# Order of work ahead of attention in a fused two-layer block: Pool's splits, value products, and eight unread products

### What is the reference?

```python
x = x + _L0_attn_ref(_layernorm(x), ...)   # gated recurrence over time
x = x + _L0_ffn_ref(_layernorm(x), ...)    # 16 routed experts
x = x + _L1_attn_ref(_layernorm(x), ...)   # h = gelu(h @ A.T + Bu_t), y = h @ C.T, then a LayerNorm
x = x + _L1_ffn_ref(_layernorm(x), ...)    # attention, then 8 gelu experts
...
# the attention inside _L1_ffn_ref
Q = (hs @ q_w + q_b).reshape(B, S, H, HD).transpose(0, 2, 1, 3)
K = (hs @ k_w + k_b).reshape(B, S, H, KPH).transpose(0, 2, 1, 3)
V = (hs @ v_w + v_b).reshape(B, S, H, KPH).transpose(0, 2, 1, 3)
scores = jnp.einsum('bhsk,bhtk->bhst', Q[..., :KPH], K) / math.sqrt(KPH)
attn = jax.nn.softmax(scores, axis=-1)
ao = jnp.einsum('bhst,bhtv->bhsv', attn, V)
```

### Which lines change?

- Pool, at the start of the attention block, waits until VectorE's six split copies are done, and only then does its two memsets and its own splits of chunks 2 and 3.
- The value products are made by chunk. Those of chunks 0 and 2 stand ahead of the turning of chunk 1, those of chunks 1 and 3 stand at the end. Their results lie in banks 0 and 2 instead of 0 and 1.
- Behind the recurrence's last eight matmul instructions TensorE makes eight products of 128x128 by 128x512 in fp32 into bank 7, which nobody reads.

```diff
                 mm = nc.tensor.matmul(ps[1][:, P * q:P * q + P], hp, wABC[:, 2, :], start=True, stop=True)
             mm.then_inc(y_ps, 1)
+            for _ in range(8):
+                idle_product()
...
         @block.gpsimd
         def _(pool):
+            pool.wait_ge(split, PARTS * NC // B)
             nc.gpsimd.memset(vs[:], 1.0).then_inc(vs_done, 1)
...
+            def values_in(q):
+                c = CHUNKS[q]
+                for i in range(4 * c, 4 * c + 4):
+                    nc.tensor.matmul(ps[2 * (i // TB)][:, LAT * (i % TB):LAT * (i % TB) + LAT], xT[:, P * i:P * i + P], wv[:],
+                                     start=True, stop=True).then_inc(v_ps, 1)
+
             turn(0)
             turn(1)
             pe.wait_ge(ld_c, ATT_LOADS)
             q_and_k(0)
             q_and_k(1)
+            values_in(0)
+            values_in(1)
             for q in (2, 3):
                 turn(q)
                 q_and_k(q)
-            for i in range(NT):
-                nc.tensor.matmul(ps[i // 8][:, LAT * (i % 8):LAT * (i % 8) + LAT], xT[:, P * i:P * i + P], wv[:],
-                                 start=True, stop=True).then_inc(v_ps, 1)
+            values_in(2)
+            values_in(3)
             pe.wait_ge(qk_done, NC)
...
-                                        ps[b][:].rearrange("p (s g e) -> p s g e", s=TB, g=NHG),
+                                        ps[2 * b][:].rearrange("p (s g e) -> p s g e", s=TB, g=NHG),
```

### Where does the old version spend its time?

One profiled execution on the slowest core, in us unless ns is written; L12 is line 12 of the kernel. 1 busy time (PEld: TensorE's weight loads), 2 busy tenths in 40 slices (PEclk: granted clock), 3 DMA queues, 4 the chain that ended last, 5 costly groups with the idle time before them and its releaser, 6 DMA issues. The chain is left out here.

```text
span 1363.0 us, 32713 instructions
## 1 busy us (share of the span) xinstructions
PE 1298.1 (95%) x12191; PEld 837.9 (61%) x12191; DVE 872.6 (64%) x2833; ACT 770.4 (57%) x3885; POOL 78.2 (6%) x130
## 2 busy tenths in 40 slices
PE   5798989999999999999999999799999999999998
PEld 3575658888788887888866666423333223236776
DVE  5896895555455554555544442799999999923333
ACT  3101215555555555555555555369899998984442
POOL 0361000000000000000000000310000000000000
PEclk9898989999999999999999999899999999998999
DMA  2001120001000000000000000000000000000001
GB/s 55 0 1 36 38 65 19 25 19 54 13 25 19 25 25 13 20 25 25 2 2 2 2 2 2 25 14 12 2 1 2 1 2 2 1 2 9 15 23 32
DMA packets 20024, 22.40 MB, mean 16 GB/s; under 512 B 4248, under 2 KB 18144, under 8 KB 19872
## 3 DMA queue, kind: packets, MB, share of 16 engines
q1 hardware_dynamic: 19040, 19.61, 5.0%
q10 hardware_dynamic: 832, 0.79, 0.2%
HBM read 18.55 MB, written 1.05 MB: 14 GB/s over the span
## 5 line engine op out<-in xcount | busy, mean ns | idle before, releaser
L803 PE MATMUL banks<-c_fill,c_A 128*128 128x320 f16 (+1 forms) x1760 | 422.3, 282 | 0.0
L1011 DVE TENSOR_TENSOR c_h<-c_hall,c_h 128x2 f16<-128x2 f32 x1024 | 164.2, 160 | 321.3 <-ACT c_hall L778 321.3
L776 ACT ACTIVATE c_h<-banks 128x2 f16<-128x2 f32 x1024 | 176.4, 172 | 278.1 <-PE banks L850 273.7
L1529 DVE TENSOR_REDUCE d_mx<-banks 128x2 f32<-128x1024 f32 x256 | 296.2, 1215 | 9.3 <-PE banks L1415 7.4
L1272 ACT ACTIVATE d_ex<-banks 128x512 f32<-128x512 f32 x512 | 270.7, 604 | 21.1 <-PE banks L1442 15.6
L853 PE MATMUL banks<-c_h,c_A 128*128 128x2 f16 x1024 | 181.6, 177 | 0.0
L818 PE MATMUL banks<-xT,wt 128*128 128x128 f32 x768 | 179.1, 315 | 0.0
L845 PE MATMUL banks<-c_h,c_A 128*128 128x2 f16 x1024 | 178.5, 174 | 0.0
L778 ACT ACTIVATE c_hall<-banks 128x2 f32<-128x2 f32 x1024 | 177.3, 173 | 0.0
L1455 PE MATMUL banks<-d_ex,d_vs 128*32 128x256 f32 x2048 | 163.2, 391 | 10.2 <-ACT d_ot L1278 10.1
L780 ACT ACTIVATE c_hq<-banks 128x2 f16<-128x2 f32 x1023 | 171.2, 167 | 0.0
(11 more groups left out here) (251 smaller groups left out, 1690.3 us busy)
## 6 DMA issues: line engine op xcount, KB each, us to landing
wt<-in_moe SPq DMA_DIRECT2D x64, 192.0 KB, 2.4
e_wt<-in_moe SPq DMA_DIRECT2D x8, 256.0 KB, 2.7
d_rows<-d_part SPq DMA_DIRECT2D x96, 8.0 KB
x<-in_x SPq DMA_DIRECT2D x4, 256.0 KB, 4.7
out_dram<-x SPq DMA_DIRECT2D x4, 256.0 KB, 2.3
d_sel<-in_sel SPq DMA_DIRECT2D x1, 768.0 KB, 5.8
wo_rep<-in_WoT ACTq DMA_DIRECT2D x8, 64.0 KB, 4.5
b_wsh<-in_moe SPq DMA_DIRECT2D x2, 192.0 KB, 3.5
```

The lines of the kernel that those rows point to most:

```text
L776: nc.scalar.activation(h1[:, s, :], guess(s), ACT.Gelu, scale=1.0 / ZSCALE).then_inc(h1_done, 1)
L803: nc.tensor.matmul(ps[6 - 2 * (s // HALF)][:, P:P + n], A12[:, 0, :], fill[:, 0:n], start=False, stop=True, skip_group_check=True)
L1529: nc.vector.tensor_reduce(mx[:, g % 2, kh, tile, 2 * heads:2 * heads + 2], banks[:, pair(use):pair(use) + 2, :], AX, ALU.max).then_inc(pai ...
```

### What were the times without the change?

| what | before |
|---|---|
| median of 3 runs | 1366.08 us |
| profiled execution, its own time | 1364.76 us |
| its span | 1363.0 us, 32713 instructions |
| busy shares | PE 95%, DVE 64%, ACT 57%, POOL 6% |
| last recurrence product ends, next block starts | 862.39 us, 869.2 us |
| first split on VectorE starts, last one ends | 875.37 us, 885.78 us |
| first score product starts | 888.28 us |
| VectorE busy, 925 to 1150 us (attention's loop) | 217.15 of 225 us |

### Faster or slower?

About level: a run takes 0.27% less time than it did.

The changed kernel took 1361.18 us (median of 20 runs, 1352.45 to 1363.69) against 1363.87 us (median of 20 runs, 1361.62 to 1367.35) for the kernel before in the same comparison. The ratio of the runs is 0.9973, 95% interval 0.9961 to 0.9985. That is 3.7 us faster by the ratio, between 2.0 and 5.3 us. The ratio itself lies inside 0.3%, its interval reaches 0.39%. The medians differ by 2.69 us; three of the twenty runs after the change took less than 1355 us, and the ratio counts them in full.

A forecast was written before the change was run, and what follows sets the result against it. Between recurrence and first score product, value products on TensorE and VectorE's splits beside Pool's end late. 1.8 us moved forward plus 1.7 of wait less 0.1 is 3.4: 1366.1 to about 1362.6 us; slower case 1371; "no change" within 0.3% (4.1 us).

The forecast's parts named there:

- Splits: Ahead of the last seven spread matmuls: with Pool held back, 2.4 us of splits per chunk; 1.7 us of wait gone.
- The memsets: VectorE's LayerNorm: loses a stall of about 1.3 us that Pool's memsets seem to cause; a four-element operation took 1.43.
- Value products: Behind the last queries and keys: half of 3.68 us remains there, 1.8 us moves forward.
- The block's start and the first transposes: Attention block's start: 0.5 us later for unread products; first transposes and queries at full clock, last queries and keys near 879.4.
- Passing on to the end: Attention loop follows VectorE, busy 217 of 225 us, so an earlier first score product should reach the end whole.
- strongest risk: Unread products delay the engines' meeting by 3 us, Pool's later splits hold second-half spreads some 5 us: 1371 us, unlikely.

### Why was the prediction right, and what it did not see?

The change was forecast to save 3.4 us, 1362.6 us and "no change" within 0.3%. The kernel took 1361.18 us, with a ratio of 0.9973 (3.7 us less), and the stretch that the change touches, from the end of the recurrence's last product to the start of the first score product, became 3.87 us shorter (25.89 to 22.02 us). The mechanism came out as forecast, with terms that were a little off. The closeness of the absolute time is in part luck: the forecast started from 1366.08 us, the median of three runs, and the kernel before took 1363.87 in twenty, 2.2 us less. So is the closeness of the two spans (3.70 us apart), since the recurrence happened to end 1.28 us earlier and the part behind the first score product took 1.45 us longer.

**The main cause.** With Pool held back until VectorE's splits are done, VectorE and Pool no longer get in each other's way in the LayerNorm and in the splits, and with the unread products and the new order, TensorE has half of the value products behind it when the splits are ready. The 3.87 us are 1.90 of a break between the spread matmuls that is gone, 1.78 of value products that no longer stand at the end, and 0.19 by which the last queries and keys start earlier. Pool's wait carries this: alone it shortens the stretch by 1.90 us, and taken out of the changed kernel it lengthens the stretch by 7.17 us, to 29.19 us from 22.02, which is 3.30 us worse than before the change. The rest is conditional on it: with Pool waiting, the new order adds 0.65 us without the unread products and 1.16 us with them, and the unread products add 0.81 us with the old order and 1.32 us with the new one. What the new order does alone was not measured.

**Splits.** The prediction read the wait of 1.73 us ahead of the last spread matmuls as the price of VectorE and Pool taking turns on the splits, and let it vanish. It did. A cast on VectorE took 0.43 us instead of 1.26, the last split ended 11.0 us into the block instead of 16.6, and the spreads followed each other without a gap. From the first weight load of the spreads to the first score product it went from 5.53 to 3.63 us, 1.90 us against the 1.7 that were forecast. The gain is larger than the wait because unbroken spread matmuls overlap: each takes 0.38 us, and five of them took 1.24.

The 2.4 us that the prediction gave to a chunk's splits were too few: they took 2.80 us (876.42 to 879.22). This did no harm only because TensorE was later still. The value products ended at 879.77, and the first weight load of the spreads came 0.28 us after the last split. The prediction had 0.9 us between the two chains, the trace 0.55.

**The memsets.** The prediction said that Pool's memsets seemed to stall a four-element operation of VectorE (1.43 us), and that the LayerNorm would lose about 1.3 us with them. With Pool's wait alone the operation takes 0.17 us, and the LayerNorm's writes start 1.13 us sooner after the recurrence's last product. The turning of chunk 1 starts no sooner there (12.20 us after that product, before 12.07), because TensorE reaches it late, and the sum had rightly put no gain on it.

**Value products.** Half of them were to leave the end: 1.8 us. From the start of the last queries and keys to the first weight load of the spreads it took 2.59 us instead of 4.37: 1.78 us less.

**The block's start and the first transposes.** The prediction charged 0.5 us for the unread products ending behind VectorE, and expected the last queries and keys 0.1 us later, counted from the recurrence's end. The unread products ended 0.54 us behind VectorE, the block starts 0.32 us later, and the last queries and keys start 0.19 us earlier (15.80 us after the recurrence's last product, before 15.99). The parts are then 0.19 + 1.78 + 1.90 = 3.87 us, which is the whole stretch.

**Passing on to the end.** The forecast let the gain in the stretch reach the end whole, because the attention loop follows VectorE. Through attention it did: from the first score product to the first product of the experts' block it took 345.16 us before and 345.15 after. Behind that 1.45 us were given back in the two profiles: the clock stood near 0.50 for about 7 us there before the change, and for about 10 us after it. The six kernels that had only parts of the change, with and without Pool's wait, took 476.3 to 476.6 us from the first score product to the end, the changed kernel 476.17, and only the one profile of the kernel before took 474.72. Whether that is the change's doing or one lucky execution is open, since only one profile of the kernel before was taken.

**What the prediction did not see.** It named as its strongest risk a late start of the block together with late splits on Pool. Neither came: the block started 0.32 us later, Pool's splits ended at 890.72 us, and no spread matmul waited for them. The real danger was on the other side, and the change carried its own cure: unread products that keep the clock up also bring the queries and keys of chunk 2 out sooner, and these release Pool into VectorE's LayerNorm. The unread products alone made the stretch 5.58 us longer. VectorE's four writes took 3.65 us instead of 1.11, TensorE was busy 1.01 us in the 4 us from 873 to 877, and the clock fell from 1.00 to 0.50. The last queries and keys started 2.18 us later than in the kernel before, and from there to the first weight load of the spreads it took 4.01 us more, as the value products took 6.93 us instead of 3.68. Only 0.61 us came back behind that, where the break between the spreads was gone. When Pool's wait was added to the unread products, in the old order, the stretch fell by 8.29 us, from 31.47 to 23.18. When Pool was let go after the LayerNorm but before the splits, the clock stayed at 1.00 and the stretch took 23.67 us: the collision of Pool's memsets and splits with VectorE's splits costs 1.65 us, and the larger part of what the wait is worth in the changed kernel, 5.52 us, lies in the LayerNorm and in the clock that it brings down.

**Whom the taking of turns hits.** The Trainium skill, in "SBUF — State Buffer", section "Who interferes with whom", states that VectorE and GpSimd share a pair of ports as an exclusive lock, that a VectorE instruction with two SBUF inputs contends only with a GpSimd instruction that reads SBUF and not with one that only writes it, and that casts and scalar operations can enter modes in which they contend with GpSimd, when their operands meet the conditions. The trace of the kernel in which Pool waited for the LayerNorm only agrees: beside a memset of Pool the subtraction took its undisturbed 0.69 us and the cast 1.26 instead of 0.43, and beside Pool's own subtraction VectorE's took 1.53 us. The sentence there that TensorE never waits on anyone speaks of these ports: with the unread products alone TensorE waited 2.55 us for a semaphore that VectorE's delayed writes raise, and then ran at a clock of 0.50.

### What carries over to other kernels?

Before an engine is made faster or kept warm, ask whom its earlier results release, and on what that one will collide: here eight unread products alone made the stretch 5.58 us longer, because they released Pool early, and Pool's wait, added to them, made it 2.71 us shorter than before. Where VectorE and Pool share work off SBUF, one after the other can be faster than side by side, if Pool's half is needed later. When two chains end close to each other (splits at 881.00 us, value products at 883.33 with Pool's wait alone), shortening one gives the difference at most, so both have to be shortened, and the parts of such a change should be priced together.

### What did the runs show of the hardware?

The largest surprise is the price of a few idle microseconds on TensorE. With the unread products alone it was busy 1.01 us in the 4 us from 873 to 877 us. The granted clock was then 0.77 from 877 to 879 us and 0.50 up to 891 us, through stretches in which TensorE was busy 2.00 of 2 us. The clock's falls also differ between executions at places that no edit touched: from 198 to 202 us the granted clock was 0.57 in the profile of before, 0.68 in that of the whole change and 1.00 in those of three kernels with parts of the change, and the recurrence's first step started between 200.2 and 207.9 us. So a gain of 1 us is read from the interval that it acts on and not from whole times, in which the changed kernel with its value products put back in one loop looked faster (1358.91 us, five runs) than the whole change (1361.18), though its stretch was 1.16 us longer.

A split cast of 128x512 on VectorE takes 0.43 us and a subtraction 0.69 us when Pool rests; sixteen fp32 matmul instructions of 128x512 took 7.03 us at the full clock, and after the last of them the next block started within 0.30 us. The trace of the changed kernel has 69 matmul records for the 72 weight loads of the spreads; where the first matmul of a group may be missing, the weight load dates it better.
